# Layer 0 of a four-layer graph network: the neighbour product in split fp32r, the normalisation on ScalarE, one dot of weights a tile

### What does this kernel compute?

```python
def _L0_gnn_ref(x, adj, W, b):
    Din = x.shape[-1]
    Wi, Wj = (W[:, :Din], W[:, Din:])
    mi = jnp.einsum('bkd,od->bko', x, Wi)
    mj = jnp.einsum('bkd,od->bko', x, Wj)
    a = adj.astype(x.dtype)
    deg = a.sum(axis=1)
    return deg[None, :, None] * (mi + b) + jnp.einsum('ij,bjo->bio', a, mj)

# --- layer 0 (adj_resnorm) ---
x = _layernorm(x + _L0_gnn_ref(x, adj, L0_gnn_W, L0_gnn_b), axis=-1)
# layers 1 to 3 follow in the same way with attention
```

### Which lines change?

x Wj is split into two fp32r halves: ScalarE writes the high one and VectorE the low one. The neighbour product becomes two fp32r matmuls that accumulate. The normalisation moves from VectorE to ScalarE as scale and bias, for which GpSimd computes -mean and -mean x rstd (Norm with shifted=True: two more 128x1 operations a tile, n_less and n_shift). ScalarE normalises tile t - 1 behind its copy of x Wj of tile t. The dots of weights are taken one on each tile instead of two on the odd ones. The normalised tiles lie in w_first, a buffer that is free at that time.

```diff
--- before.py
+++ after.py
@@ -395,15 +395,15 @@
             xt = [sb(f"xt{r}", [P, D]) for r in range(XR)]
             xT = [(sb(f"x0T_hi{b}", [P, KC, P], F32R), sb(f"x0T_lo{b}", [P, KC, P], F32R)) for b in range(2)]
             xb = sb("xb", [P, D])
-            wj = sb("wj", [P, D])
+            wj = (sb("wj_hi", [P, D], F32R), sb("wj_lo", [P, D], F32R))
             z = sb("z", [P, D])
-            x1 = [sb(f"x1_{b}", [P, D]) for b in range(2)]
+            x1 = [w_first[:, b, :] for b in range(2)]
             adj_i = sb("adj_i", [P, NODES], I32)
             adj_f = sb("adj_f", [P, NODES])
             adj_bd, zero_f = z[:, 0:P], z[:, P:P + NODES]
             none = sb("none", [P, 1])
             deg = sb("deg", [P, 1])
-            adj_T = sb("adj_T", [P, P])
+            adj_T = sb("adj_T", [P, P], F32R)
             db = sb("db", [P, D])
             turn = [ctx.enter_context(nc.psum_tensor(f"turn0{b}", [P, KC, P], F32)) for b in range(2)]
             wj_psum = ctx.enter_context(nc.psum_tensor("wj_psum", [P, D], F32))
@@ -411,7 +411,7 @@
             nb_psum = [ctx.enter_context(nc.psum_tensor(f"nb_psum{b}", [P, D], F32)) for b in range(2)]
             junk = ctx.enter_context(nc.psum_tensor("junk0", [P, D], F32))
             first_sem = sem("first_of_layer0")
-            norm = Norm(nc, ctx, "n0")
+            norm = Norm(nc, ctx, "n0", shifted=True)
             loaded = [sem(f"loaded{r}") for r in range(XR)]
             w0_loaded = [sem(f"w0_loaded{b}") for b in range(2)]
             small_loaded, b0_loaded, w0_hi_ready, w0_lo_ready = (
@@ -419,8 +419,8 @@
             zeros_set, consts_set, adj_ready, setup_step, bd_ready, bd_turned, adj_T_ready = (
                 sem("zeros_set"), sem("consts_set"), sem("adj_ready"), sem("setup_step"), sem("bd_ready"),
                 sem("bd_turned"), sem("adj_T_ready"))
-            xT_done, xT_hi_ready, xT_lo_ready, wj_done, wj_ready, wi_done, nb_done = (
-                sem("x0T_done"), sem("x0T_hi_ready"), sem("x0T_lo_ready"), sem("wj_done"), sem("wj_ready"),
+            xT_done, xT_hi_ready, xT_lo_ready, wj_done, wj_hi_ready, wj_lo_ready, wi_done, nb_done = (
+                sem("x0T_done"), sem("x0T_hi_ready"), sem("x0T_lo_ready"), sem("wj_done"), sem("wj_hi_ready"), sem("wj_lo_ready"),
                 sem("wi_done"), sem("nb_done"))
             xb_ready, own_ready, z_ready, x1_ready = sem("xb_ready"), sem("own_ready"), sem("z_ready"), sem("x1_ready")
             big_hi_ready, big_lo_ready = sem("big_hi_ready"), sem("big_lo_ready")
@@ -476,7 +476,7 @@
                         source = (W2, W3)[G - HEADS][q % KC * P:(q % KC + 1) * P, :] if late else rows(Wh_rows, q)
                         sp.dma_start(v_stage[:], source).then_inc(v_loaded, 16)
                     sp.wait_ge(x1_ready, t + 1)
-                    sp.dma_start(rows(x1_rows, t), x1[r % 2][:]).then_inc(x1_out[r % 2], 16)
+                    sp.dma_start(rows(x1_rows, t), x1[r % 2]).then_inc(x1_out[r % 2], 16)
                     if not isinstance(t, int) or t + XR < T:
                         sp.dma_start(xt[r % XR][:], rows(x_rows, t + XR)).then_inc(loaded[r % XR], 16)
 
@@ -571,15 +571,27 @@
                         x_hi(t + 1, 1 - b)
                     act.wait_ge(wj_done, t + 1)
                     ge(act, nb_done, t)
-                    nc.scalar.copy(wj[:], wj_psum[:]).then_inc(wj_ready, 1)
+                    nc.scalar.copy(wj[0][:], wj_psum[:]).then_inc(wj_hi_ready, 1)
+
+                def normalise(t, b):
+                    act.wait_ge(norm.shift_ready, t + 1)
+                    ge(act, x1_out[b], 16 * (t // 2) if isinstance(t, int) else 8 * (t - b))
+                    nc.scalar.activation(x1[b], z[:], ACT.Identity, scale=norm.rstd[:], bias=norm.shift[:]
+                                         ).then_inc(x1_ready, 1)
 
                 step(0, 0)
                 step(1, 1)
+                normalise(0, 0)
                 with act.Fori(1, T // 2 - 1) as g:
                     step(g * 2, 0)
+                    normalise(g * 2 - 1, 1)
                     step(g * 2 + 1, 1)
+                    normalise(g * 2, 0)
                 step(T - 2, 0)
+                normalise(T - 3, 1)
                 step(T - 1, 1, False)
+                normalise(T - 2, 0)
+                normalise(T - 1, 1)
 
             @block.vector
             def _(dve):
@@ -623,6 +635,10 @@
                     b = r % 2
                     if not isinstance(t, int) or t + 1 < T:
                         x_lo(t + 1, 1 - b)
+                    dve.wait_ge(wj_hi_ready, t + 1)
+                    ge(dve, nb_done, t)
+                    nc.vector.tensor_tensor(wj[1][:], wj_psum[:], wj[0][:].bitcast(F32), ALU.subtract
+                                            ).then_inc(wj_lo_ready, 1)
                     dve.wait_ge(xb_ready, t + 1)
                     dve.wait_ge(wi_done, t + 1)
                     ge(dve, x1_ready, t)
@@ -634,25 +650,19 @@
                     dve.wait_ge(z_ready, t + 1)
                     norm.dve_stats(nc, dve, t, z[:])
                     norm.dve_mean(nc, dve, t, x1_ready)
-                    if q is not None and b == 1:
+                    if q is not None:
                         dve.wait_ge(pair_loaded, pairs(q, r))
                         dve.wait_ge(v_loaded, 16 * q + 16)
-                        for k in range(2):
-                            ge(dve, v_part, 2 * q + k)
-                            if r == 1 and k == 0:
-                                ge(dve, v_kept, G)
-                            nc.vector.tensor_tensor_reduce(
-                                out=junk[:], in0=v_stage[:], in1=a_pair[:, k, :], scale=1.0, scalar=0.0,
-                                op0=ALU.mult, op1=ALU.add,
-                                accum_out=v_sums[:, r // 2, k:k + 1]).then_inc(v_part, 1)
+                        ge(dve, v_part, 2 * q + b)
+                        if r == 0:
+                            ge(dve, v_kept, G)
+                        nc.vector.tensor_tensor_reduce(
+                            out=junk[:], in0=v_stage[:], in1=a_pair[:, b, :], scale=1.0, scalar=0.0,
+                            op0=ALU.mult, op1=ALU.add,
+                            accum_out=v_sums[:, r // 2, b:b + 1]).then_inc(v_part, 1)
                         if r == GROUP - 1:
                             dve.wait_ge(v_part, 2 * q + 2)
                             nc.vector.tensor_copy(v_cols[:, bass.ts(G, KC), :], v_sums[:]).then_inc(v_kept, 1)
-                    dve.wait_ge(norm.rstd_ready, t + 1)
-
-                    ge(dve, x1_out[b], 16 * (t // 2) if isinstance(t, int) else 8 * (t - b))
-                    nc.vector.tensor_scalar(x1[b][:], z[:], norm.mv[:, 0:1], norm.rstd[:],
-                                            ALU.subtract, ALU.mult).then_inc(x1_ready, 1)
 
                 def pairs(q, r):
 
@@ -673,7 +683,7 @@
                     b = r % 2
                     pe.wait_ge(xT_hi_ready, t + 1)
                     pe.wait_ge(xT_lo_ready, t + 1)
-                    ge(pe, wj_ready, t)
+                    ge(pe, wj_lo_ready, t)
                     for part in range(2):
                         if isinstance(t, int) and t == 0:
                             pe.wait_ge(w0_lo_ready, part + 1)
@@ -687,9 +697,10 @@
                         chunks = [(c, c) for c in range(2 * part, 2 * part + 2)]
                         ins = product(nc, wi_psum[b][:], xT[b], w0, chunks, first=part == 0, last=part == 1)
                     ins.then_inc(wi_done, 1)
-                    pe.wait_ge(wj_ready, t + 1)
+                    pe.wait_ge(wj_lo_ready, t + 1)
                     ge(pe, z_ready, t - 1)
-                    nc.tensor.matmul(nb_psum[b][:], adj_T[:], wj[:], start=True, stop=True).then_inc(nb_done, 1)
+                    nc.tensor.matmul(nb_psum[b][:], adj_T[:], wj[0][:], start=True, stop=False)
+                    nc.tensor.matmul(nb_psum[b][:], adj_T[:], wj[1][:], start=False, stop=True).then_inc(nb_done, 1)
 
                 pe.wait_ge(consts_set, 8)
                 pe.wait_ge(bd_ready, 2)
```

### What does the profiler show before the change?

One profiled execution on the slowest core, in us unless ns is written; L12 is line 12 of the kernel. 1 busy time (PEld: TensorE's weight loads), 2 busy tenths in 40 slices (PEclk: granted clock), 3 DMA queues, 4 the chain that ended last, 5 costly groups with the idle time before them and its releaser, 6 DMA issues. The chain is left out here.

```text
span 3250.3 us, 64177 instructions
## 1 busy us (share of the span) xinstructions
PE 3146.7 (97%) x19289; PEld 2706.5 (83%) x19289; DVE 2345.7 (72%) x4897; ACT 1689.5 (52%) x4177; POOL 2040.7 (63%) x2669
## 2 busy tenths in 40 slices
PE   8999978999999999999999999998799999999998
PEld 6777757988888888898899888887588888888886
DVE  6777655677777777777777777774688878788786
ACT  2111115555555555555555555553466666666665
POOL 4555546566666566666666666641477877877775
PEclk9999988999999999999999999998899999999999
DMA  4333320111111111111111111111422222222220
GB/s 140 122 118 125 104 71 22 42 49 48 45 52 45 52 45 52 45 52 45 52 45 52 42 50 42 53 37 61 153 92 92 86 97 89 89 97 86 91 97 26
DMA packets 122858, 227.53 MB, mean 70 GB/s; under 512 B 14256, under 2 KB 14256, under 8 KB 122800
## 3 DMA queue, kind: packets, MB, share of 16 engines
q1 hardware_dynamic: 120240, 218.45, 19.9%
q0 software_dynamic: 2560, 8.39, 0.9%
HBM read 142.90 MB, written 83.89 MB: 70 GB/s over the span
## 5 line engine op out<-in xcount | busy, mean ns | idle before, releaser
L855 POOL TENSOR_TENSOR w_first<-xd,v_row 128x512 f32<-128x512 f32 x504 | 715.4, 1432 | 362.7 <-DMA xd<-x_scratch 325.7
L1234 PE MATMUL hp<-yT_hi,big_hi 128*128 128x256 f32 x2048 | 595.1, 291 | 0.3 <-DVE yT_lo L1096 0.3
L1234 PE MATMUL hp<-yT_lo,big_hi 128*128 128x256 f32 x2048 | 580.1, 283 | 0.0
L1234 PE MATMUL hp<-yT_hi,big_lo 128*128 128x256 f32 x2048 | 580.1, 283 | 0.0
L1248 PE MATMUL wop<-big_hi,hT_hi 128*128 128x512 f32 x1024 | 424.3, 414 | 0.0
L922 ACT ACTIVATE w_first<-w_first 128x512 f32<-128x512 f32 x504 | 316.9, 629 | 165.6 <-POOL w_first L855 165.5
L1248 PE MATMUL wop<-big_hi,hT_lo 128*128 128x512 f32 x1024 | 402.3, 393 | 0.0
L1248 PE MATMUL wop<-big_lo,hT_hi 128*128 128x512 f32 x1024 | 400.3, 391 | 0.0
L1234 PEld LDWEIGHTS hp<-yT_hi,big_hi 128*128 128x128 f32 x2048 | 393.1, 192 | 7.7 <-DVE yT_lo L1096 1.0
L1234 PEld LDWEIGHTS hp<-yT_lo,big_hi 128*128 128x128 f32 x2048 | 393.3, 192 | 2.8
L1234 PEld LDWEIGHTS hp<-yT_hi,big_lo 128*128 128x128 f32 x2048 | 393.3, 192 | 0.0
(11 more groups left out here) (196 smaller groups left out, 7899.2 us busy)
## 6 DMA issues: line engine op xcount, KB each, us to landing
xt<-in_x SPq DMA_DIRECT2D x64, 256.0 KB, 2.7
x_scratch<-x SPq DMA_DIRECT2D x64, 256.0 KB, 2.0
xa<-x_scratch SPq DMA_DIRECT2D x64, 256.0 KB, 2.7
att_hi_scratch<-att_hi SPq DMA_DIRECT2D x64, 256.0 KB, 2.0
att_lo_scratch<-who SPq DMA_DIRECT2D x64, 256.0 KB, 2.0
att_scratch<-attT SPq DMA_DIRECT2D x64, 256.0 KB, 2.0
att_hi<-att_hi_scratch SPq DMA_DIRECT2D x64, 256.0 KB, 2.8
att_lo<-att_lo_scratch SPq DMA_DIRECT2D x64, 256.0 KB, 3.7
```

The lines of the kernel that those rows point to most:

```text
L855: nc.gpsimd.tensor_tensor(terms[:, k % TR, :], xd[:], v_row[:, k, :], ALU.mult).then_inc(terms_ready, 1)
L1234: ins = nc.tensor.matmul(hp[half][:, s * 2 * P:(s + 1) * 2 * P], a, b, start=c == 0 and i == 0, stop=c == KC - 1 and i == 2)
```

### How fast was the old version?

| | |
|---|---|
| median of 3 runs | 3252.72 us (3247.37 to 3254.88) |
| profiled execution, its time and span | 3252.24 us, 3250.3 us |
| busy share of the span | PE 97%, DVE 72%, ACT 52%, POOL 63% |
| layer 0 | to about 459 us of the span |
| busy from 200 to 300 us | PE 100.0, DVE 78.9, ACT 17.0, POOL 54.7 us; granted clock 1.00 |
| normalisation on VectorE (L654), 60 to 460 us | mean 1557 ns |
| copy of x Wj on ScalarE (L574) | mean 588 ns |
| low half of the transposed x on VectorE (L607) | mean 679 ns |
| n_veps on GpSimd (L316), a 128x1 operation | mean 345 ns |
| n_rstd on GpSimd (L323), a 128x1 power | mean 749 ns |

### Faster or slower?

The kernel needs nearly the same time, 0.25% less.

| | before | after |
|---|---|---|
| median of 11 runs | 3251.73 us (3247.37 to 3254.88) | 3242.65 us (3239.67 to 3246.78) |
| ratio, 95% interval | | 0.9975 (0.9967 to 0.9983) |
| span of the profiled execution | 3250.3 us | 3241.6 us |
| first and last neighbour product in the span | 21.27 and 454.70 us | 20.74 and 446.68 us |

The kernel is 9 us faster, where 23 us were forecast. The time lies in the range, but less than half of the expected gain came.

A forecast was written before the change was run, and what follows sets the result against it. TensorE was taken to bound layer 0: 0.40 us off each of 64 tiles gives 25 us, less 1 to 3 us allowed for late loads. Expected 3229 us, range 3223 to 3246.

The forecast's parts named there:

- the allowance for late loads: Layer 0, even tiles, worst at a group's start: the dot may wait for its weights' load, 1 to 3 us lost.
- TensorE as the bound, and 0.40 us a tile: Layer 0: TensorE never waits; two fp32r matmuls hold it 0.46 us, not 0.86, making tiles 6.49 instead of 6.89 us.
- VectorE gets lighter: Layer 0: VectorE gains a 0.69 us subtraction and loses a normalisation of 1.56 us in the mean.
- Both subtractions done just ahead of the product: Layer 0 tile: both VectorE subtractions can end by about 206.7 us, and the neighbour product would begin near 206.8.
- The loop through GpSimd: Layer 0: tile pair 12.4 us, inside 12.98; if slower, 13.9 to 14.2 and about 3260 us in all (slower 0.06).

### Why was the prediction only partly right?

The prediction was that TensorE bounds layer 0, that the split neighbour product takes 0.40 us off each of 64 tiles, 25 us in all, and that late loads for the dots cost 1 to 3 us. It gave 3229 us. Of its steps the allowance for late loads failed. Measured were 3242.65 us against 3251.73 (ratio 0.9975, 0.9967 to 0.9983).

**The main cause of the outcome.** The split product gives its 25 us, and 17 us of them are lost again to a wait in VectorE's program order. The change takes a dot on each tile instead of two on the odd ones, so on even tiles the dot comes due a few microseconds behind the issue of its weights' load. VectorE waited 29.9 us for these loads between 60 and 440 us, up to 3.9 us at once. Behind the dot stands the subtraction that makes the low half of x Wj, and the new neighbour product needs it: TensorE stood still up to 2.19 us in a step. Three runs show it. With two dots on the odd tiles again and all else of the change kept, the kernel took 3228.36 us and every step of the stage but the last 6.49 to 6.51 us. With one dot a tile, but taken behind the subtraction, it took 3226.01 us. With the one-dot plan alone in the kernel before it took 3252.66 us, no different from before (ratio 1.0001, 0.9991 to 1.0011), since there the neighbour product waits for ScalarE's copy and for no subtraction of VectorE. The Trainium skill, PSUM — Partial Sum Buffer, section Engine vs sequencer instructions, says that the queues of ScalarE, VectorE and GpSimd are strictly first in, first out; the trace agrees, as the two subtractions at 191.60 and 192.20 us came only behind the dot of 190.98, though the inputs of both were there (ScalarE had made both high halves by 188.6 us).

**TensorE as the bound, and 0.40 us a tile: right.** The matmuls of the split product start 0.23 us apart and hold TensorE for 0.46 us, where the fp32 product held it 0.86 us. In the two kernels in which the subtraction is not held up (two dots on the odd tiles, and one dot behind the subtraction) the stage's 63 steps took 409.1 us, against 433.4 before: 24.4 us less. The whole kernel gained 23 and 25 us (from 3251.43 us, the median of before beside those runs, to 3228.36 and 3226.01).

**Late loads cost 1 to 3 us: this is the step that failed.** The wait was foreseen and the place too, the even tiles and worst the start of a group (eight tiles that share a pair of attention vectors); its size had no sum behind it and was wrong. It cost 17 us: 9.9 at five group starts, 1.65 by a lower clock behind one of them, and 5.6 in smaller steps. From the start of a tile's own term (VectorE's z from x Wi and xb), VectorE needs 2.4 us to the mean, 0.8 us for the dot and 1.3 us for the two subtractions: 4.5 us, where the next neighbour product comes at about 6.2 us. That leaves some 1.7 us. But the weights are asked for behind the store of the normalised tile, the load of an input tile and, at a group's start, two broadcast rows; at one such start the load was issued 0.9 us behind the own term (185.47 against 184.61) and the dot that waited for it began 5.5 us behind the issue. A wait of 3.9 us against room of 1.7 leaves 2.2 us, which is what TensorE stood still.

The trace before had part of the warning. At the same group's start its load was issued 2.1 us behind the own term:

```profile
187.09 0.73 DVE L629 SCALAR_TENSOR_TENSOR z<-wi_psum,deg,xb 128x512 f32<-128x512 f32 x1
...
189.16 0.33 SPq L477 DMA_DIRECT2D v_stage<-in_L_gnn_W_heads  x1
```

Such a load took 2.8 us in the median, which puts its landing 4.9 us behind the own term, where the dot is due at 2.4. Against room of 1.7 us that is an estimate of 0.8 us of TensorE at each group start. The rest goes with loads that landed later in the change. The transfers of both traces between 60 and 440 us (KB each, median us from issue to landing), before and after:

```profile
v_stage<-in_L_gnn_W_heads SPq DMA_DIRECT2D x13, 256.0 KB, 2.8
```

```profile
v_stage<-in_L_gnn_W_heads SPq DMA_DIRECT2D x13, 256.0 KB, 4.1
```

Why they took longer was not tried; with the one-dot plan alone in the kernel before it was 3.7 us.

**The smaller steps.** Eight steps of 6.94 to 7.24 us lost 3.9 us. In each the dot began 1.3 to 2.3 us late, with its load named in seven of them, and ended 5.43 to 5.46 us behind the start of the own term, 0.56 or 0.57 us behind the end of GpSimd's xb, whenever in this range its weights had come. So the late load put the dot beside xb, and the end of xb then set the end of the dot. Most of the other 1.5 us lie in the twelve steps of 6.59 to 6.68 us that follow a delayed product, in which no product waits for the low half.

**VectorE gets lighter: right, and no help.** From 200 to 300 us its busy time fell from 78.9 to 64.0 us. A lighter engine can still be late: it stood idle in the wrong place.

**Both subtractions done just ahead of the product (0.1 us by the prediction): right for most tiles, wrong behind a late dot.** In an undisturbed step of after VectorE took the low half from 205.60 to 206.3 us, and the product began 1.3 us later.

**The loop through GpSimd (own term, power, xb, next own term) as the tightest, and as the danger: wrong.** The two added operations took 0.19 and 0.22 us in the mean, not 0.35, and rstd fell from 0.75 to 0.56 us. In the kernel with two dots on the odd tiles VectorE waited 34 us for GpSimd's xb and no neighbour product between 60 and 440 us waited for the low half. The narrow place was VectorE's chain from the own term through the dot to the low half.

**The clock.** One step of 8.15 us had no wait for the low half: after TensorE had stood still for 2.19 us, its granted clock was 0.54 from 193.8 to 197.5 us, the lower level of 1.2 GHz for nearly all of it, and products started 0.42 us apart instead of 0.23. It cost 1.65 us, once. Nothing of it was in the prediction.

### What carries over to other kernels?

When a change makes the bounding engine depend on an operation of another engine, list what stands ahead of that operation in its engine's program order, and for each wait in the list set the latest arrival against the room left, at the worst tile of the loop. The arrival is not the median of the trace before: the loads took 2.8 us there and 4.1 us in the change. A wait that was free before (15 us of it in the kernel before with one dot a tile, at no cost) can become the bound. The cure is often an order: work that waits for a load belongs behind what the bounding engine needs, in a place where its engine is idle anyway.

### What was not expected of the hardware?

- The same dot of two 128x512 operands in SBUF took 0.70 us at 190.98 us, where GpSimd ran nothing. It took 1.49 us from 92.52 us on, while GpSimd ran xb (92.14 to 93.45) and the split of a weight block (from 93.41), and 1.83 us in the kernel before with one dot a tile, where the same split ran from 190.47 to 191.75. In the change its mean was 0.84 us. The Trainium skill, GPSIMD Engine Reference, section Specifications, says that GpSimd shares its SBUF interfaces with VectorE and that instructions of VectorE with two SBUF inputs contend; by that rule this dot should be held up beside GpSimd, and the trace agrees. It also shows how: of the change's dots, eleven began while GpSimd ran xb or the split, and each ended 0.55 to 0.58 us behind the end of that operation, whether it had begun 0.1 or 1.2 us before that end.
- The same normalisation on VectorE took 0.54 us in one place of the kernel before with one dot a tile, and 1.56 us in the mean of the kernel before. A mean from one arrangement is therefore a poor price for another, as the run with the normalisation put back showed (0.92 us there).
- ScalarE's normalisation from SBUF to SBUF with scale and bias took 0.82 us, its copy from PSUM of the same shape 0.59 us.
